# Second attention: order of the values products, eight stack slots, and a last batch finished by groups

**Trace summary.** How to read it: one execution, slowest core, us unless ns; L and a number is a source line. 1 busy time by engine, 2 the same in 40 slices (tenths; PEclk the granted TensorE clock), 3 DMA queues, 4 the chain that set the end, 5 groups by cost and what they waited for, 6 DMA issues and landing times.

```text
span 750.8 us, 9372 instructions
## 1 busy us (share of the span) xinstructions
PE 629.2 (84%) x3688; PEld 390.0 (52%) x3688; DVE 460.6 (61%) x585; ACT 292.3 (39%) x427; POOL 214.4 (29%) x247
## 2 busy tenths in 40 slices
PE   5798897688769899888798997988976989778776
PEld 2344445456535556454566773444454667445444
DVE  3527869966555676767234448088799656546653
ACT  2322141132515766547436433412312343466450
POOL 1142844330112222211124326038453210222000
PEclk9899998989788999999889999999988899889999
DMA  9500000000765655530000031000000013556600
GB/s 333 242 1 0 1 0 1 1 0 5 190 136 132 184 129 129 128 65 3 1 1 1 0 121 62 0 1 0 1 1 0 1 39 92 131 138 164 142 17 29
DMA packets 15970, 49.23 MB, mean 66 GB/s; under 512 B 2556, under 2 KB 7294, under 8 KB 13344
## 3 DMA queue, kind: packets, MB, share of 16 engines
q1 hardware_dynamic: 15928, 48.65, 24.0%
HBM read 31.47 MB, written 16.96 MB: 65 GB/s over the span
## 4 chain that ended last, share of the span: by engine, by line
PE 59%; DVE 32%; issue 3%; ACT 3%; DMA 2%; SPq 0%; POOL 0%; DVEq 0%; ACTq 0%
DVE mx L1342 6%; PE PS L713 6%; PE PS L916 5%; PE PS L568 5%; PE PS L569 5%; PE PS L930 4%; DVE PS L1152 4%; PE PS L872 3%; PE PS L834 3%; PE PS L630 3%; PE PS L897 3%; PE PS L824 2%; DVE xaP L1167 2%; DVE xm L1122 2%; DVE sx L1167 2%
## 5 line engine op out<-in xcount | busy, mean ns | idle before, releaser
L1342 DVE TENSOR_REDUCE mx<-PS 128x2 f32<-128x1024 f32 (+1 forms) x96 | 117.3, 1222 | 68.3 <-PE PS L872 42.1
L1628 ACT ACTIVATE probs<-PS 128x1024 f32<-128x1024 f32 x96 | 98.3, 1024 | 85.5 <-PE PS L897 85.1
L916 PE MATMUL PS<-probs,vp 128*32 128x256 f32 x768 | 54.9, 407 | 0.0
L687 PE MATMUL PS<-vhi,sel 128*128 128x512 f32 x64 | 37.8, 590 | 17.9 <-DVE xc L1167 5.2
L1763 POOL TENSOR_TENSOR xm<-xm,xaP 128x1024 f32<-128x1024 f32 x20 | 44.2, 2227 | 26.5 <-DVE xm L1122 26.5
L1833 POOL CAST mxs<-mx 128x8 fp32r<-128x8 f32 x32 | 6.2, 193 | 158.2 <-DVE mx L1342 158.2
L1152 DVE TENSOR_TENSOR PS<-PS,kS 128x512 f32<-128x512 f32 x64 | 43.5, 686 | 8.8 <-PE PS L690 8.7
L897 PE MATMUL PS<-stacks 51*128 51x256 f32 x384 | 42.1, 299 | 7.0 <-ACT probs L1628 6.5
L872 PE MATMUL PS<-stacks 49*128 49x512 f32 x128 | 33.5, 519 | 16.1 <-DVE mx L1342 15.6
L1771 POOL TENSOR_TENSOR sq<-sq,rr 128x512 f32<-128x512 f32 x16 | 20.4, 1276 | 79.9 <-DVE sq L1167 79.9
L897 PEld LDWEIGHTS PS<-stacks 51*128 51x128 f32 x384 | 35.5, 199 | 13.7 <-ACT probs L1628 9.4
(11 more groups left out here) (199 smaller groups left out, 1357.5 us busy)
## 6 DMA issues: line engine op xcount, KB each, us to landing
stacks<-planes SPq DMA_DIRECT2D x16, 576.0 KB
planes<-split SPq DMA_DIRECT2D x8, 768.0 KB, 3.8
stacks<-planes SPq DMA_DIRECT2D x16, 384.0 KB
planes<-split SPq DMA_DIRECT2D x8, 512.0 KB, 2.9
wa<-in_wa SPq DMA_DIRECT2D x1, 3328.0 KB, 21.7
wr<-in_w SPq DMA_DIRECT2D x3, 1024.0 KB, 6.3
planes<-split SPq DMA_DIRECT2D x24, 128.0 KB, 2.8
planes<-split SPq DMA_DIRECT2D x8, 256.0 KB, 3.9
```

The lines of the kernel that those rows point to most:

```text
L687: mm(PS[:, bank, :], R("spread", j), vhi[:, n], start=True, stop=False)
L916: last = mm(PS[32 * h:32 * h + 32, 4, (G % 2) * SEQ:(G % 2 + 1) * SEQ], vp[:, place, block + kt, head * VW:head * VW + 32], probs[:, G % 2 ...
L1342: v.tensor_reduce(out, got, AX_X, ALU.max).then_inc(s.max_ready, 1)
L1628: a(probs[:, G % 2, kk, t].rearrange("p e i q -> p e (i q)"), PS[:, 0:2, :], ACT.Exp)\
```

**Old kernel.**

| what | value |
|---|---|
| time, median of 3 (lowest to highest) | 754.08 us (753.17 to 754.45) |
| profiled execution: its time, its span | 752.92 us, 750.8 us |
| TensorE busy, share of the span | 629.2 us, 84% |
| VectorE busy | 460.6 us, 61% |
| ScalarE busy | 292.3 us, 39% |
| GpSimd busy | 214.4 us, 29% |
| mean granted clock of TensorE | 0.932 |
| 650 to 700 us: TensorE busy, granted clock | 41.40 us, 0.87 |
| 700 to 751 us: TensorE busy, granted clock | 37.45 us, 0.93 |

**Computes.**

```
Q = x @ Wq.T;  K = LN(ctx) @ Wk.T;  V = LN(ctx) @ Wv.T
p = softmax(Q K.T / 4 over the 256 keys, masked)
x = x + tanh(gate) * ((p V) @ Wo.T)
```

**Modification.** In the second attention: `PV_AT` puts both values products of a step into its first slot instead of the second. The stacks have 8 slots instead of 6, and SyncE sends and loads the units one step earlier. The query projections move from slot 0 to slot 1, beside the key projections. Output pieces are kept by VectorE after both maxima; the inversion of the denominators is cut in two halves around the next step's first maximum (batches 0 and 1) or done whole at the end of step 15 (batch 2). Batch 3 has no summed denominators: each group's denominator row is spread by one product with a constant (`den_pick`), inverted whole (256 columns) and multiplied, and its part of the output projection is accumulated in two banks that were for query scores; two residuals and two stores end the kernel. In both attentions the maxima are turned (transposed) ahead of the key scores, and ScalarE copies them ahead of its first exponential; in the first, the split of the inverse follows the third maximum.

```diff
 YSQ_STEP, YMS_STEP, YROOT_STEP, YRS_STEP, M1_STEP = 14, 15, 16, 17, 18
-SLOTS = 6
+STACK_SLOTS = (6, 8)
 UNIT_STEPS = 2
 STACK_UNITS = CH * BATCH
-RING_UNITS = SLOTS // UNIT_STEPS
 TERMS = 3
 TERM_ROWS = TERMS * HD
-PV_AT = ((1, 3), (1,))
+PV_AT = ({1: (0, 1), 3: (2, 3)}, {0: (0, 1)})
 RING = (5, 6, 7)
...
             if i == 0:
-                return [("q", b + 1, g)] if more and g < 2 else []
-            rows = {0: [(old >= 0, ("sum", old)), (more, ("k", b + 1, 0, 0))],
-                    1: [(old >= 0, ("den", old, 0)), (old >= 0, ("den", old, 1)), (more, ("k", b + 1, 1, 0))],
+                return []
+            tail = {15: [("sum", 2)], 16: [("den", 2, 0), ("den", 2, 1)], 17: [("o", 2, 0, 0), ("o", 2, 0, 1)],
+                    18: [("o", 2, 1, 0), ("o", 2, 1, 1)]}
+            last = [("dg", k - ATT_STEPS)] if 0 <= k - ATT_STEPS < GROUPS else []
+            if k >= ATT_STEPS:
+                return tail.get(k, []) + last
+            rows = {0: [(old >= 0, ("sum", old)), (more, ("q", b + 1, 0)), (more, ("k", b + 1, 0, 0))],
+                    1: [(old >= 0, ("den", old, 0)), (old >= 0, ("den", old, 1)), (more, ("q", b + 1, 1)),
+                        (more, ("k", b + 1, 1, 0))],
                     2: [(old >= 0, ("o", old, 0, 0)), (old >= 0, ("o", old, 0, 1))],
                     3: [(old >= 0, ("o", old, 1, 0)), (old >= 0, ("o", old, 1, 1))]}
-            return [piece for due, piece in rows[g] if due]
+            return [piece for due, piece in rows[g] if due] + tail.get(k, [])
...
-                slot = UNIT_STEPS * (n % RING_UNITS)
+                ring_units = STACK_SLOTS[at] // UNIT_STEPS
+                slot = UNIT_STEPS * (n % ring_units)
                 sp.wait_ge(*sent_all(at, n))
-                if n >= RING_UNITS:
-                    sp.wait_ge(s.keyscores_ready, unit(at, UNIT_STEPS * (n - RING_UNITS + 1), 0))
+                if n >= ring_units:
+                    sp.wait_ge(s.keyscores_ready, unit(at, UNIT_STEPS * (n - ring_units + 1), 0))
                 signal, _ = stacked_all(at, n)
...
                         row = 64 * e + TERM_ROWS + 1
-                        sp.dma_start(query_rows(at)[row:row + 2, k % SLOTS, :, :].bitcast(F32),
+                        sp.dma_start(query_rows(at)[row:row + 2, k % STACK_SLOTS[at], :, :].bitcast(F32),
                                      mrow[4 * e:4 * e + 4, k % 2, :]).then_inc(shift[k % 2], 16)
                     n = k // UNIT_STEPS + 2
-                    if n < STACK_UNITS:
+                    if at == 0 and n < STACK_UNITS:
                         if k % UNIT_STEPS == 0:
                             send_terms(at, n)
                         else:
+                            stack_terms(at, n)
+                    if at == 1:
+                        if k == 0:
+                            send_terms(at, 2)
+                        if k == 1:
+                            stack_terms(at, 2)
+                        if k % UNIT_STEPS == 1 and n + 1 < STACK_UNITS:
+                            send_terms(at, n + 1)
+                        if k % UNIT_STEPS == 0 and 2 < n < STACK_UNITS:
                             stack_terms(at, n)
...
-                    piece = dict(m=maxima_to_rows, sum=sum_denominators,
+                    def spread_group(g1):
+                        pe.wait_ge(s.o_kept, G0 + GROUPS * (BATCH - 1) + g1 + 1)
+                        bank = use("dg", g1)
+                        mm(PS[:, bank, 0:SEQ], K("den_pick"), O[:, (BATCH - 1) % 2, g1], start=True, stop=True)\
+                            .then_inc(s.ring_ready, 1)
+                    def output_group(g1):
+                        if g1 == 0:
+                            pe.wait_ge(s.max_ready, unit(1, ATT_STEPS, 0))
+                        pe.wait_ge(s.last_on, g1 + 1)
+                        for c in range(CH):
+                            last = mm(PS[:, 2 + c, 0:SEQ], A("o", g1, DIM, c * P, P), O[:, (BATCH - 1) % 2, g1],
+                                      start=g1 == 0, stop=g1 == GROUPS - 1)
+                            if g1 == GROUPS - 1:
+                                last.then_inc(s.last_out, 1)
+                    piece = dict(m=maxima_to_rows, sum=sum_denominators, dg=spread_group,
                                  den=spread_denominators, o=output, q=project_q, k=project_k, v=project_v)
                     if 1 <= k <= ATT_STEPS and (k - 1) % UNIT_STEPS == 0:
                         pe.wait_ge(*stacked_all(at, (k - 1) // UNIT_STEPS))
                     for i in range(KT):
                         query_score(i)
+                        due = pieces(at, k, i)
+                        if due and due[0][0] == "m":
+                            maxima_to_rows(due.pop(0)[1])
                         key_score(k - 3, i)
-                        if i in PV_AT[at]:
-                            probs_times_v(k - 4, i - 1)
-                            probs_times_v(k - 4, i)
-                        for name, *which in pieces(at, k, i):
+                        for kt in PV_AT[at].get(i, ()):
+                            probs_times_v(k - 4, kt)
+                        for name, *which in due:
                             piece[name](*which)
+                        if at == 1 and i == KT - 1 and ATT_STEPS < k < ATT_STEPS + GROUPS:
+                            output_group(k - ATT_STEPS - 1)
+                        if at == 1 and i == KT - 1 and k == ATT_STEPS + GROUPS - 1:
+                            output_group(GROUPS - 1)
                         if at == 0 and k == STEPS - 1 and i == 1:
                             hidden(0, (3,))
-                    if k == STEPS - 2:
+                    if at == 0 and k == STEPS - 2:
                         sum_denominators(BATCH - 1)
-                    if k == STEPS - 1:
+                    if at == 0 and k == STEPS - 1:
                         for c in range(CH):
...
                         last.then_inc(free, 1)
-                        wait_read(dve, at, "sum", ob)
-                        v.tensor_copy(rhigh[:, :], rden[:, :]).then_inc(s.rhigh_ready, 1)
-                        dve.wait_ge(s.rhigh_ready, BATCH * at + ob + 1)
-                        v.tensor_tensor(rlow[:, :], rden[:, :], rhigh[:, :].bitcast(F32), ALU.subtract)\
-                            .then_inc(s.rlow_ready, 1)
+                def split_inverse(ob):
+                    wait_read(dve, at, "sum", ob)
+                    v.tensor_copy(rhigh[:, :], rden[:, :]).then_inc(s.rhigh_ready, 1)
+                    dve.wait_ge(s.rhigh_ready, BATCH * at + ob + 1)
+                    v.tensor_tensor(rlow[:, :], rden[:, :], rhigh[:, :].bitcast(F32), ALU.subtract)\
+                        .then_inc(s.rlow_ready, 1)
+                def normalise_group(g1):
+                    o = O[:, (BATCH - 1) % 2, g1]
+                    bank, free = ready("dg", g1)
+                    if g1 == 0:
+                        dve.wait_ge(s.rlow_ready, BATCH * at + BATCH - 1)
+                    else:
+                        dve.wait_ge(s.last_on, g1)
+                    v.reciprocal(rden[:, :], PS[:, bank, 0:SEQ]).then_inc(free, 1)
+                    wait_read(dve, at, "dg", g1)
+                    v.tensor_tensor(o, o, rden[:, :], ALU.mult).then_inc(s.last_on, 1)
...
                         maximum(2)
+                        if has(at, k, "sum"):
+                            split_inverse(old)
                         if g == 1 and has(at, k, "o", old, 0):
                             keep_output(old, 0)
                         maximum(3)
-                    if at == 1 and not last_step:
+                    if at == 1:
                         maximum(0)
+                        if g == 1 and has(at, k - 1, "sum"):
+                            invert(old, (1,))
+                            split_inverse(old)
                         maximum(1)
-                        if has(at, k, "sum"):
-                            invert(old, (0, 1))
+                        for c in range(CH):
+                            if has(at, k, "o", old, c):
+                                keep_output(old, c)
+                        if g == 0 and has(at, k, "sum"):
+                            invert(old, (0,))
+                        if g == 3 and has(at, k, "sum"):
+                            invert(old + 1, (0, 1))
+                            split_inverse(old + 1)
                         if has(at, k, "den"):
                             for i in range(2):
                                 normalise(old, i)
-                        if has(at, k, "o", old):
-                            keep_output(old, g - 2)
-                    if last_step:
+                        if has(at, k, "dg"):
+                            normalise_group(k - ATT_STEPS)
+                    if at == 1 and last_step:
+                        for c in range(CH):
+                            n = CH * (HALVES - 1) + c
```

(65 more changed lines are left out.)

**Forecast.** The second attention, with TensorE, VectorE and one DMA chain taking turns, and its last batch set the end: 3.0 - 1.5 + 4.5 + 3.8 - 1.9 + 5.5 = 13.4 us, taken as 12; 742 us predicted, 737 to 748.

**Outcome.** Run time went up by 0.92%.

The changed kernel takes 760.57 us (median of 4, 757.73 to 761.62) against 753.62 us before: 1.0092 times as long, 95% interval 1.0065 to 1.0119, or 6.9 us slower. The profiled execution took 760.77 us.

What follows compares the result with a forecast made beforehand.

Steps and rivals of the forecast that it cites:

- The first attention taken as zero: First attention: only maxima and a split change places there, so its effect on the time was put at zero.
- strongest way to the other side: Key scores wait for maxima, clock falls, first attention loses 0.35 us in each of 16 steps: 757 us; slower 0.04.
- Values products into the wait, 3.0 us gained: Second attention, four output steps: products of 1.07 us fill the 0.84 us wait for maxima, 0.75 us saved each.
- a limit that the prediction named for the maxima: Shorter steps leave the maxima's round trip through DMA, about 4 us, less room; 12 us taken instead of 13.4.
- Query projections moved, 1.5 us back: Second attention: four query projections that filled the wait for maxima move behind it, about 1.5 us lost.
- Eight slots, 4.5 us gained: Second attention: stacks loaded a step earlier remove one step's 2.68 us late start and its lower clock, 4.5 us saved.
- Denominators, 3.8 us gained and 1.9 back: Second attention: halved, delayed reciprocals in two batches save about 3.8 us; full inversion ending step 15 delays step 16's maxima, 1.9.
- The end, 5.5 us gained: Last values products to last residual: about 5.6 us instead of 13.1, about 2 us moved ahead, 5.5 us saved.

**Why the prediction was wrong.**

The prediction was 742 us, faster; measured were 760.57 us against 753.62, slower. The main cause of the measured outcome lies in the first attention, which the prediction had set to zero: turning (transposing) the maxima ahead of the key scores on TensorE, and copying them ahead of the first exponential on ScalarE. With only that order added to the kernel before it took 759.24 us against 752.86 (6.4 us more), and the changed kernel with that order undone took 754.32 us. The rest of the change, from which 13.4 us were expected in the second attention, gave about nothing (ratio 1.0018, 0.9997 to 1.0040, with that order undone).

Point by point:

- **The first attention taken as zero.** This step failed and decides the sign: the new order costs 6.3 to 6.4 us. Two parts of it can be told apart. TensorE's: with transposes between query and key scores no weight load starts early, and one slot takes 2.25 us instead of 1.85; with 13.7 us at the lower clock in both, the first attention took 142.5 us with the transposes ahead and 140.0 us without. ScalarE's: with only its copy put back behind the exponential the kernel took 758.02 us, 2.6 us less than the changed one. In the traces that difference is no wait but a longer stretch at the lower clock: 20.5 us instead of 10.2, and 11.2 us instead of 8.1 for the step in which the first exponential runs, with TensorE busy all the time. In the changed kernel the stretch began at 217.2 us, and 10.2 us later, at 227.5 us, it went on, with the copy not running until 230.3 us; so how the copy would bring it about is open, and chance is not excluded. The exponential's table load of 1.28 us, hidden before in ScalarE's wait for the key scores, now stands behind the copy, but TensorE had no idle time there, so no trace shows a cost of it. The Trainium skill's page "ScalarE: Activation LUTs", section "What ACT_TABLE_LOAD costs", gives 1283 ns for such a load and 1380 ns more to drain. The trace agrees with the first (1.28 us); copy, load and exponential stand end to end here, so no drain is seen. The prediction had the transposes' price in its strongest way to the other side, 0.35 us in each step, but gave it no place in the sum.
- **Values products into the wait, 3.0 us gained.** The wait was real and was filled: output steps 10 and 11 fell from 5.5 to 4.8 us. But with this alone in the kernel before, the time rose by 4.2 us. Waits for maxima fell by 7.6 us and waits for DMA rose by 10.2 us, from 4.4 to 14.6: a unit's loads still took 7.5 to 7.7 us from their issue until TensorE could go on, and what TensorE saved became waiting for the next unit, with the lower clock after the longest wait. There the gain was given back, with interest, to a limit that the prediction named for the maxima and not for the stacks. In that kernel the maxima were turned behind the products; in the changed kernel, where they go first, waits for DMA are 5.6 us, and what the products' place is worth there was not measured by itself. From query scores to query scores the other two steps with an output projection did not gain the same: step 14 took 9.9 us instead of 5.7, around a wait for DMA of 2.08 us, and step 15 took 5.3 us instead of 5.5.
- **Query projections moved, 1.5 us back.** The mechanism holds: steps 1 and 2 wait 1.33 and 1.01 us before their second query scores, where it was 0.26 and 0.90 us. What the clock lost after them wasn't measured by itself.
- **Eight slots, 4.5 us gained.** The wait of 2.68 us for the stacks of step 7 went, but the maxima's transfers now queue behind the earlier loads, and key scores waited 1.87 and 2.08 us for them. With six slots and the old sending order the changed kernel was 4.1 us faster (756.45 us), and with the first attention's order undone as well the ratio to the kernel before fell from 1.0018 to 0.9985. So this term gained nothing and most likely had the wrong sign; each of the two comparisons is near the edge of its noise. How all of those 4.1 us arise is open.
- **Denominators, 3.8 us gained and 1.9 back.** Steps 12 and 13 together fell from 12.0 to 8.8 us, 3.2 us of gain. Steps 8 and 9 rose from 12.2 to 15.1 us: the halved inversion keeps its PSUM bank until after the next step's first maximum, and the transposes of step 9 need that bank; they waited 2.35 us, a coupling that the prediction missed. The wait at step 16 was 1.63 us; 1.9 were forecast.
- **The end, 5.5 us gained.** Right in mechanism and nearly in size. From the last values products to the last residual it took 6.2 us (5.6 forecast) instead of 13.1. From the last maximum the end took 20.2 us instead of 24.5, 4.3 us less where 5.5 were forecast, and 20.0 to 20.2 us in all five variants of the changed kernel. From the start of step 16, with the new wait in it, it is 24.7 us instead of 27.0.

With the first attention's order and the slots both undone the kernel took 752.93 us against 752.91 (ratio 0.9985, 0.9960 to 1.0009). What is left of the change then gains at the end what it loses in its steps: in its trace the second attention takes 85.4 us from first to last maximum instead of 82.0, and the end behind it 20.2 us instead of 24.5.

**What to carry to other kernels.**

Before a wait is filled, look at the next limit: here steps of 5.5 us hid the 7.5 us that a unit's loads take from issue to use, and filling 0.8 us of wait uncovered them. A reordering that helps a loop whose steps are short for a transfer's latency can hurt the same loop where they are long, so price it in every loop that shares the code (here 4.9 us lost in one without it, 6.3 us in the other with it). Before a longer step is put down to an instruction that moved, compare the time at the lower clock and the idle time of the engine that sets the pace: here a table load was exposed and nothing waited for it, while 10 us more at the lower clock made one step 3 us longer.

**What the runs showed of the hardware.**

- Groups of matmuls on part of the rows hand over 0.1 us faster to one another than to transposes on all rows: query to key scores starts 0.33 us apart when adjacent; with the transposes between, the starts are 0.44 and 0.31 us apart, and the projection behind begins 0.44 us after the key scores where it began 0.22 us after the transposes.
- In all nine traces the granted clock falls to its lower level in the first attention's first two steps, where TensorE waits 1.32 us at a time for maxima. It stays there for 10.2, 13.7 or 20.5 us, for the most part with TensorE busy without a gap. Between 230 and 240 us this gives 0.54 to 0.61 with the new order, 0.86 before, 0.99 with only the copy put back and 1.00 with the whole order put back.
- A transfer of 4 KB issued right behind two loads of 384 KB (maxima behind a unit's stacks) was waited for until 5.4 us after its issue; with little else in the queue, in the kernel before, the maxima landed about 2.4 us after theirs (issued 723.33, waited for until 725.76 us).
